# Masked Gram logit: each group of the input stream loaded as two halves, each with its own semaphore

## The edit

Each group's load is split along its triples into two loads of eight triples, for 128 lanes each as before. Each half has its own semaphore for each slot, and TensorE waits for a half before the step that reads it, instead of for the whole group at its start. The rows are 512 bytes, as before; the remainder is not changed.

```diff
-        x_loaded = [sem(f"x_loaded_{s}") for s in range(RING)]
+        x_loaded = [[sem(f"x_loaded_{s}_{k}") for k in range(STEPS)] for s in range(RING)]
...
                 rows = x_rows[first_row:first_row + TURN * LANES, :]
-                sp.dma_start(x_ring[:, slot, :, :],
-                             rows.rearrange("(g p) d -> p g d", p=2 * LANES)[0:ALL_LANES, :, :])\
-                  .then_inc(x_loaded[slot], 16)
+                by_lane = rows.rearrange("(g p) d -> p g d", p=2 * LANES)
+                for k in range(STEPS):
+                    sp.dma_start(x_ring[:, slot, k * STEP:(k + 1) * STEP, :],
+                                 by_lane[0:ALL_LANES, k * STEP:(k + 1) * STEP, :])\
+                      .then_inc(x_loaded[slot][k], 16)
...
             def group(g):
-                pe.wait_ge(x_loaded[g % RING], 16 * (g // RING + 1))
                 for a, b in HEADS:
                     step = g * STEPS + a // STEP
+                    if a % STEP == 0:
+                        pe.wait_ge(x_loaded[g % RING][a // STEP], 16 * (g // RING + 1))
                     if a % STEP == 0 and step >= BUFS:
 
                         pe.wait_ge(multiplied, step - BUFS + 1)
```

## What the kernel has to compute

```
r_x: (2048, 40, 128) float32, W: (40, 40) float32
mask  = triu(ones(40, 40), k=1)
gram  = einsum('bfd,bgd->bfg', x, x)
logit = einsum('bfg,fg->b', gram, W * mask)
return logit[:, None]
```

## Where the time went without the edit

| | |
|---|---|
| time, median of 3 runs | 171.25 us (170.99 to 171.54) |
| time of the profiled execution | 171.28 us |
| its span | 169.5 us |
| TensorE busy / VectorE / ScalarE / GpSimd | 94% / 75% / 70% / 30% |
| share of the 16 DMA engines taken by the queue of x | 96.2% |
| data moved by it | 44.71 MB |
| loads of the ring, median from issue to landing | 42, 10.6 us |

### Its profile

How to read it: one execution, slowest core, us unless ns; L and a number is a source line. 1 busy time by engine, 2 the same in 40 slices (tenths; PEclk the granted TensorE clock), 3 DMA queues, 4 the chain that set the end, 5 groups by cost and what they waited for, 6 DMA issues and landing times.

```text
span 169.5 us, 2514 instructions
## 1 busy us (share of the span) xinstructions
PE 159.7 (94%) x376; PEld 67.2 (40%) x376; DVE 127.9 (75%) x136; ACT 118.2 (70%) x767; POOL 50.1 (30%) x55
## 2 busy tenths in 40 slices
PE   7499999999999999999999999999999999999850
PEld 7334444444444344333443434343434334343310
DVE  0014878887888888888788888788888788887792
ACT  3006688877788687886777776778776787866681
POOL 3001322432234322342222432222432223432240
PEclk9999999999999999999999999999999999999997
DMA  3999999999999999999999999999999999999300
GB/s 96 293 291 290 291 290 291 292 289 292 289 289 291 290 291 288 289 292 290 291 289 292 289 289 292 292 289 287 287 291 296 290 291 291 291 290 250 68 0 2
DMA packets 24376, 44.81 MB, mean 264 GB/s; under 512 B 1585, under 2 KB 2865, under 8 KB 24369
## 3 DMA queue, kind: packets, MB, share of 16 engines
q1 hardware_dynamic: 24217, 44.71, 96.2%
q10 hardware_dynamic: 152, 0.02, 0.1%
HBM read 44.71 MB, written 0.01 MB: 264 GB/s over the span
## 4 chain that ended last, share of the span: by engine, by line
issue 56%; POOL 22%; PE 12%; DMA 3%; DVE 2%; POOLq 1%; ACTq 1%; DVEq 0%
POOL products L166 22%; PE y L187 12%; DMA w_lanes<-in_L_rec_W_dram 3%; DVE products L238 1%; POOLq L175 1%; DVE end_products L283 1%; ACTq L314 1%; DVE lane_sums L254 0%; DVE lane_sums L242 0%; POOLq L172 0%; PE end_totals L229 0%; DVE weights L260 0%; DVE end_logits L294 0%; DVE logits L289 0%; DVEq L259 0%
## 5 line engine op out<-in xcount | busy, mean ns | idle before, releaser
L187 PE MATMUL y<-x_ring,weights 120*120 120x512 f32 x336 | 152.4, 610 | 2.9 <-DVE weights L260 2.4
L301 ACT ACTIVATE products<-products 120x128 f32<-120x128 f32 x378 | 111.2, 295 | 44.6 <-DVE products L238 44.6
L238 DVE TENSOR_TENSOR products<-y,x_ring 120x1024 f32<-120x1024 f32 x84 | 102.9, 1225 | 30.6 <-PE y L187 27.9
L187 PEld LDWEIGHTS y<-x_ring,weights 120*120 120x120 f32 x336 | 60.1, 186 | 90.1 <-issue 62.2
L166 POOL TENSOR_TENSOR products<-products 120x448 f32<-120x448 f32 x42 | 47.7, 1136 | 113.5 <-DVE products L238 113.5
L301 ACT ACTIVATION_READ_ACCUMULATOR products<-products (+1 forms) x378 | 70.7, 187 | 0.0
L242 DVE TENSOR_REDUCE lane_sums<-products 120x448 f32 (+1 forms) x42 | 25.6, 609 | 0.1
L209 PE MATMUL y<-zeros 120*120 120x128 f32 x20 | 4.6, 424 | 1.1 <-DVE zeros L257 1.1
L260 DVE TENSOR_TENSOR weights<-w_lanes,mask 120x120 f32<-120x120 f32 x1 | 0.3, 284 | 6.7 <-DMA w_lanes<-in_L_rec_W_dram 6.7
L209 PEld LDWEIGHTS y<-zeros 120*120 120x120 f32 x20 | 4.3, 317 | 1.1 <-DVE zeros L257 1.1
L203 PEld LDWEIGHTS totals<-batch_ones,lane_sums 120*96 120x96 f32 x12 | 2.0, 163 | 3.1 <-issue 3.1
(11 more groups left out here) (14 smaller groups left out, 2.4 us busy)
## 6 DMA issues: line engine op xcount, KB each, us to landing
x_ring<-in_r_x_dram SPq DMA_DIRECT2D x42, 0.5 KB, 10.6
x_end<-in_r_x_dram SPq DMA_DIRECT2D x2, 240.0 KB, 7.4
x_end<-in_r_x_dram SPq DMA_DIRECT2D x1, 120.0 KB, 4.3
w_lanes<-in_L_rec_W_dram ACTq DMA_DIRECT2D x3, 6.2 KB
x_end<-in_r_x_dram SPq DMA_DIRECT2D x1, 40.0 KB, 4.8
out_dram<-logits SPq DMA_DIRECT2D x1, 6.8 KB
out_dram<-end_logits SPq DMA_DIRECT2D x1, 1.2 KB
out_dram<-end_logits ACTq DMA_DIRECT2D x1, 0.0 KB
```

Of the source, the lines that this page charges most:

```text
L187: return nc.tensor.matmul(into, weights[:, :], moving, start=True, stop=True)
L238: nc.vector.tensor_tensor(products[:, g % PRODS, a:b, :], y[:, (g * STEPS + k) % BUFS, :, :], x_ring[0:LANES, g % RING, a:b, :], ALU.mult) ...
L301: last = nc.scalar.activation(prods[:, j, :], prods[:, j, :], ACT.Copy, accum_out=lane_sums[:, bass.ds(first_sum + j * apart, 1)])
```

## Forecast, written ahead of the run

The prediction took the kernel to be bound by its input stream from about 28 us on. It summed 171.25 us - 1.85 us (overlap at the end) + 0.8 us (added loads) to 170.2 us, range 169.2 to 172.0 us.

## On the chip

Faster: a run takes 1.1% less time than it did.

| | before | after |
|---|---|---|
| time, median of 20 runs each | 171.43 us (170.97 to 172.09) | 169.50 us (169.06 to 171.31) |
| ratio after / before | | 0.989 (95% interval 0.9872 to 0.9908) |
| time and span of the profiled execution | 171.28 / 169.5 us | 169.33 / 167.6 us |

The change takes 1.9 us off, 1.1%.

A forecast was written before the change was run, and what follows sets the result against it.

The forecast's parts named there:

- The stream bounds the kernel, and earlier starts in its middle gain nothing: Steady stretch: input stream sets the pace at 290 GB/s, 3.6 us a group; TensorE starting on half a group gains nothing.
- 1.85 us leave the end: At the last group: four of eight matmuls run while its second half arrives, saving half of 3.69 us, 1.85 us.
- 42 added loads cost 0.8 us: In the full stream: added completions cost 0.8 us, a sixth of the 4.5 us bound at 0.108 us a load.
- The start is set by the weights: At the kernel's start: the weights, not the first group, set the start; no gain was counted there.

## Looking back

### Why the prediction was right

**The main cause.** The kernel became 1.9 us faster mainly because TensorE works on the first half of the last groups while the last half is still arriving. With the same small loads, but both waits at the start of a group, the kernel took 170.83 us instead of 169.50: waiting for each half by itself is worth 1.33 us. The traces show where: the stream's last piece of the bulk lands at the same time (157.34 us before, 157.47 us after), but after it four matmuls of the bulk run (1.98 us) instead of eight (3.69 us), and the remainder's matmuls begin 1.59 us earlier.

**The stream bounds the kernel, and earlier starts in its middle gain nothing: right.** The rate is 290 GB/s before and after. Halving only the first group and the last two gave 169.71 us, the same as halving all within the intervals.

**1.85 us leave the end: right in its mechanism, the size too high.** The prediction let the first four of the last group's eight matmuls run before its second half lands, half of 3.69 us. The matmuls behind the last landing shrank by 1.71 us, the landing itself was 0.13 us later, and by medians the wait for each half was worth 1.33 us. The prediction argued from the last group alone. That was too narrow: with the last group alone in halves the kernel took 170.23 us, a gain of 1.2 us. TensorE's matmuls then ran as one block from 149.60 us to the remainder's: it comes free of the group before the last only at 156.90 us in the kernel before, 0.44 us ahead of the last landing, so it cannot use the early first half for long. In the changed kernel it is half a group ahead by then. The first group and the last two in halves took 169.71 us, but most of the 0.5 us between these two kernels is the earlier stream (below); that the group before the last must be halved too is not shown.

**42 added loads cost 0.8 us: wrong, the term is zero or too small to see.** The price was a sixth of one mean packet on every engine for each load. Quartering the loads, 84 more again, gave 168.94 us and not the 171.1 us that this price asks for. That kernel also has a smaller first load, but two others part this: with waits as before, halving all 42 groups gave a ratio of 0.9961 and halving only the first 0.9978, so 41 added loads cost nothing that shows. The mean time of a packet was a bound far above the thing it bounded, and the sixth had no row behind it. On the semaphore's own share, the Trainium skill, "DMA: Bandwidth & Descriptors", section "Anatomy of one DMA", says that its write is nearly free on this chip and that the fixed cost of a load is mostly the wait for the confirmation of its last bytes. It describes loads issued by GpSimd, but the runs agree: added completions did not lengthen a full queue. The same page, section "Bandwidth", advises loads of 1 MiB or more, from single loads issued by GpSimd; here 1.05, 0.52 and 0.26 MB all run at 290 GB/s with several of them in flight.

**The start is set by the weights: wrong for what counts.** The first matmul does wait for the weights in the kernels before and after (8.14 and 6.70 us). But the end is set by the stream, and the stream starts quicker when its first load is small: 163 GB/s before, 235 GB/s after in the window from 2 to 4 us, worth 0.5 us at 290 GB/s. In the middle of the stream, at about 66 us, the same group has landed 0.66 us earlier. Halving the first group alone, with TensorE still waiting for the whole of it, took 0.5 us off (171.00 against 171.51 us, ratio 0.9978, 0.9961 to 0.9996). This is the smaller part of the gain, and the less certain one: its interval nearly touches no change, and in the profiled execution of the changed kernel the lead is gone by the last landing. That the prediction left it out and priced the added loads too high are two errors; both made the forecast too slow.

**The sum.** Predicted were -1.85 and +0.8, so -1.05 us and 170.2 us (169.2 to 172.0) from 171.25 us. Measured are about -1.3 from the overlap, -0.5 to -0.6 from the start and nothing for the loads: -1.9 us, from 171.43 to 169.5 us. The direction came out for the reason given; that the size is only 0.7 us off is in part luck, since an overlap put 0.5 us too high stood against the missing 0.5 us of the start.

### What to carry to other kernels

Where a stream of loads set the pace, cutting the loads in pieces gained only at its two ends: at the last landing, where the work still to be done shrank to one piece, and at the first, where the stream got going sooner. Count at the end how much the consumer still has to do when the last bytes land, and also when it comes free of the piece before: if that is only just ahead of the last landing, the consumer's own work becomes the bound, and cutting the last load alone gives part of the gain (1.2 us of 1.9 here). Check too what a quicker consumer does with its spare time: an idle gap before the last work can cost it the clock.

### What the runs showed of the hardware

- A gap of 2.26 us before TensorE's last eight float32 matmuls, with all groups but the last in halves, was followed by a granted clock of 0.50 (1.2 GHz), and they took 5.39 us instead of 3.69 us. With gaps of 0.4 to 1.0 us in the other kernels the eight took 3.66 to 3.69 us. The kernel was 2.3 us slower than before. A second case stands at the start of the kernel with two loads a group and both waits: after a gap of 2.04 us, up to 7.40 us, the granted clock was 0.50 from 9 to 11 us. In the changed kernel a gap of 1.41 us, up to 6.70 us, was followed by 1.00. The Trainium skill, "TensorE: Matmul & The Clock Gate", section "Part 1: The HAM clock gate", states the rule: the throttled clock is the default, and activity releases it. These two falls after a gap agree with it.
- The granted clock in the rows of the first microseconds does not fit the pace. In the kernel before, the row from 8 to 10 us says 1.00, yet TensorE's weight loads there come 0.85 us apart, as they do at 0.50 in the kernel with the gap of 2.26 us. From 14.2 us on they come 0.43 us apart. In the changed kernel they are 0.43 us apart from 7.22 us on. None of this moved the end, which the stream sets.

```profile
9.14 0.32 PEld L187 LDWEIGHTS y<-x_ring,weights 120*120 120x120 f32 x1 [0.53 <-issue]
9.99 0.32 PEld L187 LDWEIGHTS y<-x_ring,weights 120*120 120x120 f32 x1 [0.53 <-issue]
...
14.20 0.18 PEld L187 LDWEIGHTS y<-x_ring,weights 120*120 120x120 f32 x1 [0.47 <-issue]
14.63 0.18 PEld L187 LDWEIGHTS y<-x_ring,weights 120*120 120x120 f32 x1 [0.25 <-issue]
```

- From 2 to 4 us the queue of x moved 151 and 163 GB/s in the two kernels whose first load is a whole group, 218 to 235 GB/s in the five where it is a half, and 280 GB/s with a quarter.
- The shape of a load changed its packets. The page's lines of packets, first before, then after:

```profile
DMA packets 24376, 44.81 MB, mean 264 GB/s; under 512 B 1585, under 2 KB 2865, under 8 KB 24369
```

```profile
DMA packets 89560, 44.81 MB, mean 267 GB/s; under 512 B 2257, under 2 KB 89553, under 8 KB 89553
```

  Loads of 16 rows a lane went as 21,504 packets of 2 KB (four rows each), those of eight or four rows as packets of 512 bytes. The steady rate was 290 GB/s either way. Why sixteen rows are joined and eight are not, and whether it is this or the size that makes a small first load start sooner, stays open: both changed at once in every kernel here, and no run parts them.
